# A graph-network kernel on one core: third count accumulator, half hand-overs and a new order on VectorE in layer 0's first pass

## The edit

Four things change, all in the first pass of layer 0.

1. `REGIONS` is 3: slices go through the halves of `pp3` and `pp1[:, 0:512]`. Which slice an accumulator held last is worked out by `evictions_before`, and PE waits for that slice's eviction.
2. `HALVES` is 2: a group is handed from PE to ACT in two halves of two chunks. `taken` and `weighted` count two per group; ACT casts the edge numbers before it waits for `taken`.
3. `HOTS` is 3: a third buffer of the node one-hot; DVE waits for `taken` of one group earlier.
4. `compare` on DVE calls its parts in another order: bucket one-hot, node one-hot and the unit's one-hots, then ranks, row numbers and histogram.

SP's waits count halves, but name the same groups as before. ACT has one more wait at the start of the pass, for the tables stored.

```diff
-REGION, REGIONS = 512, 2
+REGION, REGIONS = 512, 3
+HOTS = 3
+HALVES = 2
+PER_HALF = KC // HALVES
...
-        region = [pp[3][:, 0:512], pp[3][:, 512:1024]]
+        region = [pp[3][:, 0:512], pp[3][:, 512:1024], pp[1][:, 0:512]]
...
+        def region_of(n, s, j):
+            return (s * NS[n] + j) % REGIONS
+        def evictions_before(n, s, j, first):
+            last = [(n, s, i) for i in range(j)]
+            last = [(n, a, i) for a in range(s) for i in range(NS[n])] + last
+            last = [(n - first, a - SLOTS, i) for a in range(SLOTS) for i in range(NS[n - first])] + last if n - first >= 0 else last
+            last = [(a - s, marks(m, i) + i) for m, a, i in last if region_of(m, a % SLOTS, i) == region_of(n, s, j)]
+            return last[-1][0] * SLICES + last[-1][1] if last else None
...
             def load_window(g, s, turn):
                 after(sp, hot0_ready, g - 2)
...
-                after(sp, taken, g - 2)
+                after(sp, taken, HALVES * (g - 2))
...
-            def weigh_rows(g, rs):
-                act.copy(rows0[:, rs, :, T0W - 1], edge_cols[:, 1, ds(g * KC, KC)])
-                for k in range(KC):
+            def weigh_half(g, rs, h):
+                for k in range(h * PER_HALF, (h + 1) * PER_HALF):
...
             def weigh(g, s, turn):
-                act.wait_ge(taken, g + 1)
                 after(act, scattered[s % 3], 16 * KC * (2 * turn + s // 3))
-                weigh_rows(g, s % 3).then_inc(weighted, 1)
+                number_rows(g, s % 3)
+                for h in range(HALVES):
+                    act.wait_ge(taken, HALVES * g + (h + 1))
+                    weigh_half(g, s % 3, h).then_inc(weighted, 1)
                 act.wait_ge(pos_made, g + (POS0 + 1))
...
             def take_group(g, s, turn):
                 pe.wait_ge(hot0_ready, g + 1)
                 pe.wait_ge(window_in[s % 3], 16 * (2 * turn + s // 3 + 1))
-                after(pe, weighted, g)
-                take_rows(s % 3, s % 2).then_inc(taken, 1)
+                for h in range(HALVES):
+                    after(pe, weighted, HALVES * (g - 1) + (h + 1))
+                    take_half(s % 3, s % HOTS, h).then_inc(taken, 1)
...
-                    if j >= REGIONS:
-                        pe.wait_ge(evicted, u * SLICES + (EVICTED0 + j - (REGIONS - 1)))
-                    elif not isinstance(u, int) or u:
-                        pe.wait_ge(evicted, u * SLICES + (EVICTED0 + (NS[n] - 1 - SLICES if j == 0 else 0)))
+                    emptied = evictions_before(n, s, j, isinstance(u, int))
+                    if emptied is not None:
+                        pe.wait_ge(evicted, u * SLICES + (EVICTED0 + emptied))
...
             def nodes_of(g, s, turn):
                 dve.wait_ge(rel_in[s % 3], 16 * (2 * turn + s // 3 + 1))
-                after(dve, taken, g - 1)
-                by_node(s % 2, rel_bc[:, s % 3, :]).then_inc(hot0_ready, 1)
+                after(dve, taken, HALVES * (g - (HOTS - 1)))
+                by_node(s % HOTS, rel_bc[:, s % 3, :]).then_inc(hot0_ready, 1)
...
             def compare(g, s, turn, n, stored):
                 slot_of = lambda n: (s + n) % SLOTS
+                if there(g + 3):
+                    buckets_of(g + 3, slot_of(3))
                 if there(g + 2):
                     nodes_of(g + 2, slot_of(2), turn + (s + 2) // SLOTS)
+                if n is not None:
+                    unit_hots(g, s, turn, n)
                 if there(g + 1):
                     rank_of(g + 1, slot_of(1))
-                if there(g + 3):
-                    buckets_of(g + 3, slot_of(3))
-                if there(g + 1):
                     row_of(g + 1)
                 if there(g + 2):
                     count_of(g + 2, slot_of(2))
-                if n is not None:
-                    unit_hots(g, s, turn, n)
```

More of the change, by code:

```diff
@@ L260, in program @@
         cols = part(acc, at0, (KC,), bf16)
-        hot0 = part(acc, at0 + KC, (2, KC, P))
-        window0 = part(acc, at0 + KC + 2 * GE, (3, T0W))
+        hot0 = part(acc, at0 + KC, (HOTS, KC, P))
+        window0 = part(acc, at0 + KC + HOTS * GE, (3, T0W))
         rel_b = part(acc, at0 + KC, (NQ, GE), bf16)
-        at0 += KC + 2 * GE + 3 * T0W
+        at0 += KC + HOTS * GE + 3 * T0W
         none_left = part(acc, at0 + 3 * KC * NBK // 2, (GE - EREST,), bf16)[0:1, :]
@@ L287, in program @@
         at0 += 3 * GE // 2
-        in_window = part(acc, at0, (2,))
-        lo_count = part(acc, at0 + 2, (2,))
-        at0 += 2
+        in_window = part(acc, at0, (HOTS,))
+        lo_count = part(acc, at0 + HOTS, (2,))
+        at0 += HOTS
         hi_x, miss_x = part(acc, at0 + 2, (1,)), part(acc, at0 + 4, (2, KC))
@@ L462, in program @@
         DONE0, ADDED0 = NQ, NQ + 1
-        held_made, HELD0 = weighted, NG
+        held_made, HELD0 = weighted, HALVES * NG
         top_made, rest_made, mid_made, low_made = a_act, a_dve, b_act, b_dve
@@ L1093, in weigh_rows, with number_rows @@
                 return i
+            def number_rows(g, rs):
+                act.copy(rows0[:, rs, :, T0W - 1], edge_cols[:, 1, ds(g * KC, KC)])
             def weigh(g, s, turn):
-                act.wait_ge(taken, g + 1)
                 after(act, scattered[s % 3], 16 * KC * (2 * turn + s // 3))
-                weigh_rows(g, s % 3).then_inc(weighted, 1)
+                number_rows(g, s % 3)
+                for h in range(HALVES):
+                    act.wait_ge(taken, HALVES * g + (h + 1))
+                    weigh_half(g, s % 3, h).then_inc(weighted, 1)
                 act.wait_ge(pos_made, g + (POS0 + 1))
@@ L1112, in keep_counts @@
                     act.activation(to[:, j * hs:j * hs + m, place, :],
[L1113 removed]
+                                   region[region_of(n, s, j)][:, 0:m * w].rearrange("p (h w) -> p h w", w=w),
                                    ACT.Copy).then_inc(evicted, marks(n, j))
@@ L1141, in rows_extra @@
                 take(act, z_taken)
-                weigh_rows(g, 0).then_inc(z_rows, 1)
+                number_rows(g, 0)
+                weigh_half(g, 0, 0)
+                weigh_half(g, 0, 1).then_inc(z_rows, 1)
             def layer0_rows():
                 act.wait_ge(w_down, NQ)
+                for n in range(2):
+                    act.wait_ge(tab_stored[n], 16 * STORES)
                 keep_before(0, 0)
@@ L1364, in spread_rel, with take_half @@
                 return i
-            def take_rows(ws, hs):
-                for k in range(KC):
+            def take_half(ws, hs, h):
+                for k in range(h * PER_HALF, (h + 1) * PER_HALF):
                     i = pe.matmul(row_at(picked_ps, k), hot0[:, hs, k, :], window0[:, ws, :], start=True, stop=True)
@@ L1405, in count_units @@
                     m = min(hs, NT - j * hs)
-                    if j >= REGIONS:
-                        pe.wait_ge(evicted, u * SLICES + (EVICTED0 + j - (REGIONS - 1)))
-                    elif not isinstance(u, int) or u:
-                        pe.wait_ge(evicted, u * SLICES + (EVICTED0 + (NS[n] - 1 - SLICES if j == 0 else 0)))
+                    emptied = evictions_before(n, s, j, isinstance(u, int))
+                    if emptied is not None:
+                        pe.wait_ge(evicted, u * SLICES + (EVICTED0 + emptied))
                     for k in range(CHUNKS_OF[n]):
                         at = (k * NT + j * hs) * w
-                        i = pe.matmul(region[(s * NS[n] + j) % REGIONS][:, 0:m * w], lhs[:, s % 2, k, :],
+                        i = pe.matmul(region[region_of(n, s, j)][:, 0:m * w], lhs[:, s % 2, k, :],
                                       rhs[s % 2][:, at:at + m * w], start=(k == 0), stop=(k == CHUNKS_OF[n] - 1))
@@ L1431, in products_extra @@
                 take(pe, z_win)
-                take_rows(0, 0)
+                take_half(0, 0, 0)
+                take_half(0, 0, 1)
                 pe.matmul(hist, hist_lo[:, 0, :], hist_hi[:, 0, :], start=False, stop=False).then_inc(z_taken, 1)
@@ L1897, in count_of @@
                 dve.wait_ge(hot0_ready, g + 1)
-                count_nodes(g, s % 2, node_hi[:, ds(g, 1)]).then_inc(hist_ready, 1)
+                count_nodes(g, s % 2, node_hi[:, ds(g, 1)], s % HOTS).then_inc(hist_ready, 1)
             def row_of(g):
@@ L1950, in compare_extra @@
                 step(dve.tensor_tensor(idx[:, 0, :], miss_x[:, 0, :], pos_t[:, ds(g * KC, KC)], ALU.add))
-                count_nodes(g, 0, hi_x).then_inc(z_hot, 1)
+                count_nodes(g, 0, hi_x, 0).then_inc(z_hot, 1)
                 take(dve, z_done)
```

4 lines of the change are left out of this document (2 added, 2 removed).

## The computation

```python
def layer0(x, rows, cols, vals):                  # rows = src, cols = dst, vals = edge_weight
    x_hyp = expmap0(x, 1.0)
    gamma = 2.0 / (1.0 - sum(x_hyp * x_hyp, -1, keepdims=True))
    gx = gamma * x_hyp
    num = segment_sum(vals[:, None] * gx[cols], rows, N_NODES)
    den = segment_sum(vals * (gamma[:, 0] - 1.0)[cols], rows, N_NODES)[:, None]
    return logmap0(mobius_scalar_mul(0.5, num / safe(den), 1.0))
x = layernorm(x + layer0(x, src, dst, edge_weight))
```

## Where the time went without the edit

| | |
|---|---|
| median of 3 runs | 7989.3 us (7960.16 to 7990.88) |
| profiled execution, span | 7944.3 us |
| PE busy in the whole span | 5379.2 us (68%) |
| DVE, ACT busy | 3670.4 us (46%), 2415.2 us (30%) |
| POOL busy | 4173.0 us (53%) |
| first pass of layer 0 | about 160 to 3010 us of the span |
| POOL's scatters L947 | 1559.0 us in 1564 instructions; idle before them 1293.2 us, of which for ACT's L1100 826.4 us |

### One profiled run, no edit

One profiled execution on the slowest core, in us unless ns is written; L12 is line 12 of the kernel. 1 busy time (PEld: TensorE's weight loads), 2 busy tenths in 40 slices (PEclk: granted clock), 3 DMA queues, 4 the chain that ended last, 5 costly groups with the idle time before them and its releaser, 6 DMA issues. The chain is left out here.

```text
span 7944.3 us, 120830 instructions
## 1 busy us (share of the span) xinstructions
PE 5379.2 (68%) x31703; PEld 3574.1 (45%) x31704; DVE 3670.4 (46%) x13167; ACT 2415.2 (30%) x7333; POOL 4173.0 (53%) x4233
## 2 busy tenths in 40 slices
PE   2665555655656667965888862574488886788887
PEld 2443433433333336853554542463255443455455
DVE  4665555555555556783233245324423325223324
ACT  3333333444444447872111100233211111111003
POOL 1665555555455551005666655555666664566663
PEclk6777777777778888987899976787799997889998
DMA  9443343444344447869886521454455553555553
GB/s 217 102 100 96 101 105 103 113 110 111 109 115 121 127 127 200 240 185 269 225 226 190 173 82 35 116 163 146 153 166 174 173 175 132 164 164 171 180 174 102
DMA packets 984634, 1178.63 MB, mean 148 GB/s; under 512 B 226973, under 2 KB 848653, under 8 KB 984244
## 3 DMA queue, kind: packets, MB, share of 16 engines
q1 hardware_dynamic: 480450, 715.24, 30.9%
q0 software_dynamic: 132000, 264.37, 11.1%
q10 hardware_dynamic: 371794, 194.27, 9.1%
HBM read 795.90 MB, written 365.24 MB: 146 GB/s over the span
## 5 line engine op out<-in xcount | busy, mean ns | idle before, releaser
L910 POOL DMA_INDIRECT work<-table,src_t x2097 | 1992.2, 950 | 1131.8 <-issue 561.5
L1480 PE MATMUL pp<-shared 128*128 128x504 bf16 (+6 forms) x9990 | 2079.5, 360 | 541.7 <-issue 391.2
L947 POOL DMA_INDIRECT bucket_rows<-work,idx x1564 | 1559.0, 997 | 1293.2 <-ACT idx L1100 826.4
L1480 PEld LDWEIGHTS pp<-shared 128*128 128x128 bf16 x9990 | 979.1, 103 | 1472.3 <-issue 594.0
L1112 ACT ACTIVATE shared<-pp 128x490 bf16<-128x490 f32 (+11 forms) x1128 | 588.0, 551 | 1027.8 <-remote 538.3
L2018 DVE TENSOR_TENSOR acc<-acc,pp 128x80 f32 x525 | 124.8, 238 | 1626.0 <-remote 1081.4
L1463 PE MATMUL pp<-work 128*128 128x80 f32 x4194 | 607.3, 285 | 152.2 <-issue 103.9
L1463 PEld LDWEIGHTS pp<-work 128*128 128x128 f32 x4194 | 599.7, 205 | 241.0 <-issue 189.0
L1368 PE MATMUL pp<-acc 128*128 128x130 f32 x3128 | 580.7, 346 | 151.9 <-ACT work L1091 132.7
L1368 PEld LDWEIGHTS pp<-acc 128*128 128x128 f32 x3128 | 557.9, 256 | 238.5 <-issue 124.1
L1412 PE MATMUL pp<-shared 128*128 128x490 bf16 (+18 forms) x1200 | 334.4, 398 | 448.4 <-ACT shared L1112 221.2
(11 more groups left out here) (408 smaller groups left out, 7959.5 us busy)
## 6 DMA issues: line engine op xcount, KB each, us to landing
shared<-bucket_rows SPq DMA_DIRECT2D x220, 520.0 KB
shared<-counts SPq DMA_DIRECT2D x126, 882.0 KB
shared<-counts SPq DMA_DIRECT2D x126, 840.0 KB
acc<-rel_rows SPq DMA_DIRECT2D x391, 128.0 KB
work<-table,src_t POOLq DMA_INDIRECT x2097
expert_rows<-zeros ACTq DMA_DIRECT2D x65, 516.0 KB
shared<-counts SPq DMA_DIRECT2D x42, 798.0 KB
shared<-counts SPq DMA_DIRECT2D x42, 787.5 KB
```

Source lines behind the costliest of these rows:

```text
L910: pool.indirect_dma_start(out=msg[:, i % SLOTS, k, :], out_offset=None, in_=table, in_offset=bass.IndirectOffsetOnAxis(ap=src_t[:, at:at + ...
L947: pool.indirect_dma_start(out=bucket_rows, out_offset=bass.IndirectOffsetOnAxis(ap=idx[:, s, k:k + 1], axis=0), in_=rows0[:, s % 3, k, :], ...
L1480: i = pe.matmul(bank[c][:, 0:COLS[n]].rearrange("p (k w) -> p k w", w=PACK * w), x3(b, h)[:, part3, :], ring[:, q % RING, 0:TB * COLS[n]]. ...
```

## On the chip

The edit saved 1.7% of the run time.

The changed kernel takes 7836.1 us (7818.8 to 7846.2, four runs), against 7984.2 us before beside it: 0.9826 of the time before, 95% interval 0.9802 to 0.9849, or **148 us less** (0.5% would be 40). The forecast was 7785, 204 us less than the 7989 of the runs known then, range 7610 to 8020. The profiled execution has a span of 7817.1 us where the one before had 7944.3: 127 us less, of which 116 lie in the first pass (its last scatter starts at 2891.1 us, before at 3007.0).

A forecast was written before the change was run, and what follows sets the result against it. The pass was taken as bound by a loop of waits, with POOL's 826.4 us for ACT's cast all that could be won. Terms of 119 + 37 + 48 = 204 us off 7989 gave 7785 us, range 7610 to 8020.

The forecast's parts named there:

- What bounds the pass: First pass of layer 0: bound by a loop of waits; POOL's 826.4 us for ACT's cast is all that can be won.
- Third accumulator: PE's count slices: from three slices a turn on, removes waits for ACT to empty an accumulator just filled; 119 us won.
- Cast ahead: ACT's cast of edge numbers leaves the path from taken to POOL's scatter: 0.20 us in each of 185 waits, 37 us.
- Two halves: PE's hand-over to ACT: weighing overlaps the product; 48 us won, half of the 96 us at best.
- Buffer and order: DVE's third node one-hot buffer and new order of parts: no gain and no loss, 0 us.
- a whole scatter interval every two turns: Rival, chance 0.14: the second taken of a group costs 1.27 us per two-turn period, 249 us; slower, 8080 us.
- The feared 250 us for the later ranks: DVE's new order: without cover for the later ranks, 1.35 us in each of 185 waits, 250 us lost.
- longer bursts: Rival, chance 0.18: POOL scatters three groups on end instead of two, 123 waits instead of 185; 7660 us.
- the granted clock: Rival, chance 0.06: PE's work in more pieces pays one more slow octet each period, 200 us; 7980 us.

The follow-up runs named there:

- the pair without halves: The changed kernel with the hand-over whole, the cast of edge numbers ahead of ACT's wait for taken, then behind it: 0.9785 and 0.9808 of the time before.

## Review

### Why the prediction was right, and where not

- **What bounds the pass**: right. POOL's wait for ACT's cast was the pot, and it fell by 102.5 us (826.4 to 723.9) while the pass lost 116.
- **Third accumulator, 119 us**: right in mechanism and size, 128 (97 to 160) alone. By number of slices, forecast and then the excess over turns with two that the accumulator alone took away in its trace: three slices 59 and 55, four 51 and 35, five 9 and 13. By the Trainium skill, "Perfetto Trace Analysis", section "Tensor Engine Instruction (MATMUL, LD_WEIGHTS)", lateness would come with each write's acknowledge and not with the scatters; with plain stores the signal follows the estimated end by 0.01 us, so the acknowledge by itself takes no microseconds here.
- **Cast ahead, 37 us**: over-sized; some 18 by the pair without halves, with intervals that overlap. Why it is not all of the 37 was not looked into.
- **Two halves, 48 us won**: the step that failed. "I take the half" should have been a small loss: with the cast's gain off, some 44 us lost alone (26 + 18), and 18 in the changed kernel. The prediction named the reason among its rivals, that with held signals "taken" comes late twice, but priced it at a whole scatter interval every two turns, 249 us, and then left it out of the sum. Measured, the second half's weighing comes 0.35 us a turn later in the mean, partly made good; the gap is over that rival's 1.27 us in 39 of 391 turns.
- **Buffer and order, 0**: the other step that failed, by 49 us (29 to 70), of which 22 (7 to 37) came with the buffer alone. The buffer was put at nothing because "the path runs through ACT", and the waits of PE's product do end at ACT; still the gain came. The order was put at nothing because PE's L1412 "hardly waits for DVE (0.2 and 0.6 us)", but those rows are of the turns with three slices alone: over 338 to 2960 us it is 29.1 us. Which wait the two shorten on the way to POOL stays open. The feared 250 us for the later ranks did not come.
- The two errors point opposite ways (85 forecast for cast and halves against 26 lost; 0 against 49 won). The sum was 204 because the first is larger, and the measured 148 is the sum of the right terms: 128 − 26 + 49. That the total came as near as it did is therefore in part luck.
- **The rivals**: waits of POOL did not become fewer (187 for 185), so no longer bursts; the granted clock did not fall (0.77 in the pass, as before). So the fall to the lower clock between bursts, which the Trainium skill describes in "TensorE: Matmul & The Clock Gate", section "HAM oscillation — how this bites in real kernels", took no more here than it did before.

### What to carry to other kernels

Where an engine waits for a buffer that it filled itself in the same turn, one more buffer is worth what the turns with that wait cost over those without it, and this can be read from stretches of the same trace. Splitting a hand-over buys overlap at the price of one more wait in series; here, where the producer's signals came late by microseconds, it lost, so look first at how long after the producer's end the consumer starts. Read a wait's size over all stretches before a part is put at nothing: 0.2 and 0.6 us in one were 29 in the pass. And check the name that a view gives to a wait against the times: what was named a wait for DVE's one-hot started 0.11 us behind ACT's weighing.

### What was not expected of the hardware

In the pass with POOL's indirect scatters PE's signals come late, "taken" by 3.2 us in the mean between 200 and 900 us, and those of ACT and DVE, as far as the trace has them, by 0.01. With plain stores of as many rows from the same engine all of them come within 0.01 us, and the turn falls from about 7 us to 4.0 to 5.7, with PE's granted clock at 0.92 in place of 0.77 in the pass. What in an indirect scatter does that stays open; scattered addresses and the indices were not tried apart. A plain store keeps POOL 0.56 us, a scatter 0.96 to 1.00. A fourth accumulator was not tried: the pass now uses both halves of each of the kernel's four accumulator tensors, `pp0` to `pp3`.
